# Two blocks made into one: operand jobs and attention of a transformer kernel

**Profiler page.** How to read it: one execution, slowest core, us unless ns; L and a number is a source line. 1 busy time by engine, 2 the same in 40 slices (tenths; PEclk the granted TensorE clock), 3 DMA queues, 4 the chain that set the end, 5 groups by cost and what they waited for, 6 DMA issues and landing times. The chain is left out here.

```text
span 4665.3 us, 87336 instructions
## 1 busy us (share of the span) xinstructions
PE 3651.0 (78%) x33692; PEld 1696.6 (36%) x33692; DVE 3073.2 (66%) x6261; ACT 2513.9 (54%) x3319; POOL 748.4 (16%) x736
## 2 busy tenths in 40 slices
PE   5999999957775886768865887768866788658879
PEld 2555555524532223322323223322233223232236
DVE  4666666653356984589655994569845895569931
ACT  3555555533244783457642774447834576427733
POOL 2434343320112001300013001120013000130000
PEclk9999999978887997979977998879978899769979
DMA  1000000012124211422124221242114221242201
GB/s 53 5 10 5 10 5 1 1 53 83 30 71 110 48 38 60 111 54 45 33 65 120 45 47 34 72 109 45 38 62 113 51 51 27 65 120 48 49 20 32
DMA packets 239654, 237.58 MB, mean 51 GB/s; under 512 B 23854, under 2 KB 210314, under 8 KB 238090
## 3 DMA queue, kind: packets, MB, share of 16 engines
q1 hardware_dynamic: 239242, 231.91, 19.1%
HBM read 137.55 MB, written 93.43 MB: 50 GB/s over the span
## 5 line engine op out<-in xcount | busy, mean ns | idle before, releaser
L1276 ACT ACTIVATE probs<-psum 128x1024 f32<-128x1024 f32 x1472 | 1498.1, 1026 | 423.3 <-PE psum L1210 406.2
L1291 DVE TENSOR_REDUCE mp<-psum 128x1 f32<-128x400 f32 (+1 forms) x3072 | 1602.5, 569 | 128.8 <-PE psum L1180 107.9
L1180 PE MATMUL psum<-kst,qst 57*128 57x400 bf16 (+1 forms) x3072 | 548.2, 353 | 345.7 <-DVE mp L1291 271.0
L1223 PE MATMUL psum<-probs,v_ctx 128*9 128x256 f32 (+1 forms) x9984 | 776.7, 384 | 0.0
L1210 PE MATMUL psum<-qst,kst 57*128 57x256 bf16 (+1 forms) x5888 | 595.4, 282 | 0.0
L799 DVE TENSOR_REDUCE mp<-psum 128x2 f32<-128x928 f32 (+1 forms) x256 | 287.3, 1122 | 304.2 <-PE psum L618 303.6
L312 POOL TENSOR_SCALAR rstd<-mv 128x2 f32<-128x2 f32 x84 | 19.1, 227 | 2784.7 <-DVE mv L338 2784.5
L1210 PEld LDWEIGHTS psum<-qst,kst 57*128 57x128 bf16 (+1 forms) x5888 | 180.0, 97 | 603.8 <-issue 557.5
L1304 DVE TENSOR_REDUCE nm<-psum 128x2 bf16<-128x512 f32 x448 | 289.4, 693 | 125.0 <-PE psum L1187 112.3
L1180 PEld LDWEIGHTS psum<-kst,qst 57*128 57x128 bf16 x3072 | 152.2, 94 | 560.2 <-DVE mp L1291 404.5
L747 ACT ACTIVATE probs<-psum 128x1024 f32<-128x1024 f32 (+1 forms) x256 | 248.3, 970 | 160.6 <-PE psum L644 154.6
(11 more groups left out here) (199 smaller groups left out, 4619.0 us busy)
## 6 DMA issues: line engine op xcount, KB each, us to landing
kst<-k_ctx_parts SPq DMA_DIRECT2D x192, 350.2 KB
qst<-q_parts SPq DMA_DIRECT2D x416, 56.0 KB
k_ctx_parts<-hi_layers SPq DMA_DIRECT2D x72, 300.0 KB, 4.0
k_ctx_parts<-mid_layers SPq DMA_DIRECT2D x72, 200.0 KB, 3.4
kst<-k_self_parts SPq DMA_DIRECT2D x192, 56.0 KB
q_parts<-hi_layers SPq DMA_DIRECT2D x24, 384.0 KB, 2.6
l_moe_w<-in_L_w SPq DMA_DIRECT2D x32, 256.0 KB, 2.7
W<-in_layers SPq DMA_DIRECT2D x7, 1155.0 KB
```

Of the source, the lines that this page charges most:

```text
L1180: mm = pe.matmul(psum[:, bank(n + hh), 0:cut[c + 1] - cut[c]], qst[rows, r, j, qt * P:(qt + 1) * P], kst[rows, r, j, cut[c]:cut[c + 1]], s ...
L1223: mm = pe.matmul(psum[VW * c:VW * c + VC, AB, 0:S], v[0:n, b, t, 4 * quad + c, :], probs[0:n, m % NP, (2 * hh + j) * S:(2 * hh + j + 1) * ...
L1276: act.activation(probs[0:n, s % NP, :], psum[0:n, slot(("step", s)):slot(("step", s)) + 2, :].rearrange("p a n -> p (a n)"), ACT.Exp, scal ...
L1291: dve.tensor_reduce(mp[:, u % 2, 2 * j + qt, hh, c:c + 1], psum[:, bank(n + hh), 0:cut[c + 1] - cut[c]], op=ALU.max, axis=AX.X).then_inc(m ...
```

**Starting point.**

- median of 3 runs: 4662.05 us (4660.34 to 4670.31)
- profiled execution, its own time and its span: 4667.31 us, 4665.3 us
- PE, DVE, ACT, POOL busy: 78%, 66%, 54%, 16%
- mean granted TensorE clock: 0.899
- one load `kst<-k_ctx_parts` (192 issued in the span), one load `qst<-q_parts` (416): 350.2 KB, 56.0 KB
- stores `k_ctx_parts<-hi_layers`, `<-mid_layers`, `q_parts<-hi_layers`, median from issue to landing: 4.0, 3.4, 2.6 us
- HBM read and written: 137.55 MB, 93.43 MB

**Computes.**

```python
for i in range(NL):                                  # NL = 6
    xn = _adaln(x, noise_emb, n1_w[i], n1_b[i])
    q, k, v = jnp.split(xn @ qkv_w[i].T, 3, axis=-1)
    q = _rope(q.reshape(B, L, H, HD))
    k = _rope(k.reshape(B, L, H, HD))
    v = v.reshape(B, L, H, HD)
    x = x + _attn(q, k, v, src_mask).reshape(B, L, D) @ so_w[i].T
    xn = _adaln(x, noise_emb, n2_w[i], n2_b[i])
    q = _rope((xn @ cq_w[i].T).reshape(B, L, H, HD))
    k = _rope((context @ ck_w[i].T).reshape(B, LC, H, HD))      # LC = 1601
    v = (context @ cv_w[i].T).reshape(B, LC, H, HD)
    x = x + _attn(q, k, v, ctx_mask).reshape(B, L, D) @ co_w[i].T
    ...
```

**Change tried.**

`make_operands` is gone, and its work is done in the block of `attention`, ahead of it on each engine. VectorE, GpSimd and ScalarE work through the jobs as before, without the values; on TensorE the jobs go round two pairs of PSUM banks in place of three. SyncE issues the loads of the first units (2 for a cross attention, 3 for a self attention) as soon as the stores of job `needed(u)` have been issued, and each load waits until the stores of the first `needed(u)` jobs have landed: 6 of 18 jobs for the first four units of a cross attention, 2 of 4 for the first eight of a self attention. The value matmuls stand on TensorE between the pairs of `max_first`, one ahead of each pair, and ScalarE copies them out there. Thirteen pairs of blocks are changed: the first attention and the two of each of six layers.

```diff
-    def make_operands(jobs, vjobs, par):
+    def attention(bufs, NK, k_dram, v, o_tok, jobs, vjobs, par, needed):
...
         mixA, mixB, tot, rest, hi, mid, lo = par
         parts = (hi, mid, lo)
-        steps = 2 * (NJ + 2)
-        late = min(NV, 5)
-        at = [v * 2 * NJ // (NV - late) for v in range(NV - late)] + [2 * NJ + 4 * v // late for v in range(late)]
-        v_after = [[v for v in range(NV) if at[v] == i] for i in range(steps)]
...
-                for j in range(NJ + 2):
-                    job = jobs[j] if j < NJ else None
-                    if job is not None:
-                        n, bank = job["n"], 2 * (j % JB)
-
-                        wait(pe, rotated, 2 * (j - JB + 1))
-                        pe.matmul(psum[:, bank, 0:n], job["w"], job["rhs"], start=True, stop=True).then_inc(straight_made, 1)
-                    for v in v_after[2 * j]:
-                        value(v)
-                    if job is not None and job["ws"] is not None:
-                        pe.matmul(psum[:, bank + 1, 0:n], job["ws"], job["rhs"], start=True, stop=True).then_inc(swapped_made, 1)
-                    for v in v_after[2 * j + 1]:
-                        value(v)
-
...
-    def attention(bufs, NK, k_dram, v, o_tok):
-
-
+        VBANKS = (7, 1, 3)
...
                     wait(sp, scored, KT * (u - RING + 1))
+                    for i in range(JB):
+                        wait(sp, parts_out[i], 16 * 3 * len(range(i, needed(u), JB)))
                     for hh in range(2):
...
-                for u in range(LOADS_AHEAD):
+                first = list(range(LOADS_AHEAD))
+                for j, job in enumerate(jobs):
+                    n = job["n"]
+                    for part, done in enumerate((hi_done, mid_done, lo_done)):
+                        slots = [s for s in range(BIAS) if job["parts"][s] == part]
+                        step = slots[1] - slots[0] if len(slots) > 1 else 1
+                        src = parts[part][:, j % JB, 0:n].unsqueeze(1).to_broadcast([P, len(slots), n])
+                        sp.wait_ge(done, j + 1)
+                        sp.dma_start(job["dst"](slice(slots[0], slots[-1] + 1, step)), src).then_inc(parts_out[j % JB], 16)
+                    while first and j >= needed(first[0]):
+                        load(first.pop(0))
+                for u in first:
                     load(u)
                 for u in range(UNITS):
                     rows(u)
                     if u + LOADS_AHEAD < UNITS:
                         load(u + LOADS_AHEAD)
+                for i in range(JB):
+                    wait(sp, parts_out[i], 16 * 3 * len(range(i, NJ, JB)))
                 for h in range(2):
...
-                for u, g in max_first:
+                def value(i):
+                    xT, weights, tiles, dst, bias = vjobs[i]
+                    if i == 0:
+                        pe.wait_ge(acc_cleared, 1)
+                    else:
+                        pe.wait_ge(rotated, 2 * NJ)
+                    wait(pe, v_read, i - len(VBANKS) + 1)
+                    for t, (k, n) in enumerate(tiles):
+                        to = psum[0:n, VBANKS[i % len(VBANKS)], t * D:(t + 1) * D]
+                        mm = pe.matmul(to, xT[:, k:k + n], weights, start=True, stop=bias is None)
+                        if bias is not None:
+                            mm = pe.matmul(to, ones_row[0:1, 0:n], bias, start=False, stop=True)
+                    mm.then_inc(v_made, 1)
+
+                for j, job in enumerate(jobs):
+                    n, to = job["n"], 2 * (j % 2)
+                    wait(pe, rotated, 2 * (j - 1))
+                    pe.matmul(psum[:, to, 0:n], job["w"], job["rhs"], start=True, stop=True).then_inc(straight_made, 1)
+                    if job["ws"] is not None:
+                        pe.matmul(psum[:, to + 1, 0:n], job["ws"], job["rhs"], start=True, stop=True).then_inc(swapped_made, 1)
+                for i, (u, g) in enumerate(max_first):
                     if g == 0 and u - 1 in turn_first:
                         turn_max(u - 1)
+                    if i < NV:
+                        value(i)
                     max_pair(u, g)
+                pe.wait_ge(v_read, NV)
...
+                for j in range(NJ):
+                    high(j)
+                    if j >= 1:
+                        middle(j - 1)
+                value(0)
+                middle(NJ - 1)
+                for i, (u, g) in enumerate(max_first):
+                    if g == 0 and u - 1 in turn_first:
+                        rows(u - 1)
+                    if 1 <= i < NV:
+                        value(i)
                 for u in turn_first:
-                    rows(u)
+                    if ("max", u + 1, 0) not in [("max", *x) for x in max_first]:
+                        rows(u)
...
                 dve.memset(psum[:, AB, 0:S], 0.0).then_inc(acc_cleared, 1)
+                for j, job in enumerate(jobs):
+                    n, frm = job["n"], 2 * (j % 2)
+                    dve.wait_ge(straight_made, j + 1)
+                    wait(dve, total_made, j - JB + 1)
+                    if job["ws"] is None:
...
+                remainder(NJ - 1)
                 for u, g in max_first:
                     max_pair(u, g)
...
+    def self_jobs(u):
+
+        return 2 * (u // QUADS // 2 + 1)
...
-        make_operands(jobs, vjobs, par)
-        attention(bufs, S, k_first_d, v_self, o_tok)
+        attention(bufs, S, k_first_d, v_self, o_tok, jobs, vjobs, par, needed=self_jobs)
...
-            make_operands(jobs, vjobs, par)
-            attention(bufs, SC, k_ctx_d, v_ctx, o_tok)
+            attention(bufs, SC, k_ctx_d, v_ctx, o_tok, jobs, vjobs, par, needed=lambda u: NTOK // 512 + 4 * (u // QUADS + 1))
```

More of the change, by code:

```diff
@@ L1057, in make_operands @@
-        clear()
-    def attention(bufs, NK, k_dram, v, o_tok):
+        VBANKS = (7, 1, 3)
         kst, qst, probs, mp, nm, oT, rec, zeros, srow = bufs
@@ L1266, in copy_o, with middle, value, high @@
                     act.activation(oT[:, u % 2, :], psum[:, AB, 0:S], ACT.Copy).then_inc(o_copied, 1)
+                def middle(j):
+                    n = jobs[j]["n"]
+                    act.wait_ge(rest_done, j + 1)
+                    act.activation(mid[:, j % JB, 0:n], rest[:, j % JB, 0:n], ACT.Copy).then_inc(mid_done, 1)
+                def value(i):
+                    _, _, tiles, dst, _ = vjobs[i]
+                    act.wait_ge(v_made, i + 1)
+                    act.activation(dst, psum[0:tiles[0][1], VBANKS[i % len(VBANKS)], 0:len(tiles) * D].rearrange("k (t h e) -> k t h e", t=len(tiles), h=H),
+                                   ACT.Copy).then_inc(v_read, 1)
+                def high(j):
+                    n = jobs[j]["n"]
+                    act.wait_ge(total_made, j + 1)
+                    wait(act, parts_out[j % JB], 16 * 3 * (j // JB))
+                    act.activation(hi[:, j % JB, 0:n], tot[:, j % JB, 0:n], ACT.Copy).then_inc(hi_done, 1)
+                for j in range(NJ):
[9 more added lines that the diff above has]
+                        value(i)
                 for u in turn_first:
-                    rows(u)
+                    if ("max", u + 1, 0) not in [("max", *x) for x in max_first]:
+                        rows(u)
                 for s in range(LAST + 1):
@@ L1319, in normalise, with remainder @@
                                       o[:, :, :, 0:HD], rec[:, u % 2, :, :].unsqueeze(3).to_broadcast([P, QT, 4, HD]), ALU.mult).then_inc(max_read, 1)
-                dve.memset(psum[:, AB, 0:S], 0.0).then_inc(acc_cleared, 1)
+                def remainder(j):
+                    n = jobs[j]["n"]
+                    dve.wait_ge(hi_done, j + 1)
+                    wait(dve, lo_done, j - JB + 1)
+                    dve.tensor_tensor(rest[:, j % JB, 0:n], tot[:, j % JB, 0:n], hi[:, j % JB, 0:n], ALU.subtract).then_inc(rest_done, 1)
+                dve.memset(psum[:, AB, 0:S], 0.0).then_inc(acc_cleared, 1)
+                for j, job in enumerate(jobs):
[3 more added lines that the diff above has]
+                    if job["ws"] is None:
+                        dve.tensor_scalar(mixA[:, j % JB, 0:n], psum[:, frm, 0:n], job["bias"], None, ALU.add).then_inc(rotated, 2)
+                    else:
+                        of = lambda a: a.rearrange("p (b s) -> p b s", s=job["cos"].shape[2])
+                        dve.tensor_tensor(of(mixA[:, j % JB, 0:n]), of(psum[:, frm, 0:n]), job["cos"], ALU.mult).then_inc(rotated, 1)
+                        dve.wait_ge(swapped_made, j + 1)
+                        dve.tensor_tensor(of(mixB[:, j % JB, 0:n]), of(psum[:, frm + 1, 0:n]), job["sin"], ALU.mult).then_inc(rotated, 1)
+                    if j >= 1:
+                        remainder(j - 1)
+                remainder(NJ - 1)
                 for u, g in max_first:
@@ L1329, in _, with last_part @@
                         normalise(turn_o_at[s])
+            @block.gpsimd
```

(21 more changed lines are left out.)

**Forecast.** The prediction took latency to bound each of thirteen boundaries: last stores land, block closes, then the first unit loads. Savings of 6 x 7 + 7 x 3.5, about 66 us, rounded down to 62, gave 4600 us, range 4560 to 4645.

**Outcome.** The kernel now needs 1.1% less time.

The changed kernel takes 4613.45 us (median of 4 runs, 4604.55 to 4618.05), the kernel before 4663.47 us beside it. The ratio is 0.9888 with a 95% interval of 0.9869 to 0.9908: 50 us, or 1.1%, less. The profiled execution has a span of 4616.3 us at a mean granted clock of 0.911.

What follows compares the result with a forecast made beforehand.

Steps and rivals of the forecast that it cites:

- three losses: Given back: 5.5 us for loads under the jobs and 3.5 us for values per cross attention, 1 us for values per self attention.
- the shortening of the two gaps: Before the first maxima: nearly all 14.3 us saved in a cross attention, 4.5 us in a self attention.
- The loads under the jobs: Cross attention's jobs, near their stores' limit: two units, 1.62 MB, need 7.4 us at 218 GB/s, of which 5.5 counted.
- The value out of the way of the first job: Cross attention: the first value leaves the place between the first job's two matmuls, saving about 1.7 us.
- Values between the maxima of a cross attention: Values enter a phase bound by VectorE; TensorE makes them slower at the lower clock: 3.5 us lost.
- the clock's rise: Cross attention's maxima: TensorE, busy without a break, should be at the higher clock after some 4 us.
- the strongest way to a slower kernel: Low clock through the maxima, loads at 7.4 us, two banks costing 5 us, self attentions saving nothing: about 4727 us; slower 0.09.
- Values in the self and the first attention: Values in each of these seven attentions cost 1 us, taken off the 4.5 us saved.
- the 66 us of the prediction's terms: Whole kernel: 6 x 7 us for cross attentions plus 7 x 3.5 us for the others, rounded down to 62.

**Why the prediction was right, and where some of its terms were off.**

It said that the time falls because the first units' loads come under the jobs, with three losses, and gave 4600 us (4560 to 4645). Measured were 4613.45 us.

**The main cause: the first load no longer waits for the last store.** In a cross attention VectorE waited 14.4 us between the last remainder and the first maximum, in a self attention 11.3 us; after the change it is 0 and 5.9 us. When the first units were loaded only after all stores, all else as in the changed kernel, the gaps were 12.8 and 9.9 us and the kernel took 4669.29 us, no faster than the one before (ratio 1.0005, 0.9995 to 1.0014). Making one block of two is worth 1.6 us of the cross attention's gap and 1.4 us of the self attention's, and the longer maxima spend that again: from start to last output, in that kernel, a cross attention took 376.2 us (377.1 before), a self attention 95.9 (95.2 before). The prediction put the shortening of the two gaps at 14.3 and 4.5 us; it measured 14.5 and 5.4.

**The loads under the jobs: sized a little low.** The prediction said that the stores are near the limit of the DMA engines and that 1.62 MB of loads cost 5.5 us, 7.4 at most. They cost 7.0 us: the jobs took 51.2 us when no unit was loaded under them, 58.2 us with two and 55.3 us with one (59.8 us with two units and three pairs of banks). The windows of the jobs in the changed kernel (window, length, busy PE, PEld, DVE, ACT, POOL; clock, DMA share, GB/s) show where:
```profile
1400.00:1410.00 10.00, 5.08 (x13) 2.27 (x14) 5.76 (x11) 2.89 (x6) 7.05 (x8) 1.00 0.87 206
1410.00:1420.00 10.00, 1.37 (x4) 0.43 (x3) 1.27 (x3) 0.96 (x2) 1.61 (x2) 0.81 0.92 220
1420.00:1430.00 10.00, 9.67 (x26) 5.32 (x26) 6.42 (x13) 3.86 (x8) 8.36 (x9) 0.68 0.86 245
```
From 1410 to 1420 us every engine is nearly idle and DMA is 92% busy. SyncE is not what holds them up; its queue and ScalarE's, at that place:
```profile
1407.69 0.51 SPq L1027 DMA_DIRECT2D qst<-zeros  x1
1408.56 0.38 SPq L1041 DMA_DIRECT2D k_ctx_parts<-hi_layers  x1
...
1411.66 1.47 SPq L1041 DMA_DIRECT2D k_ctx_parts<-hi_layers  x1
1419.14 0.36 SPq L1041 DMA_DIRECT2D k_ctx_parts<-mid_layers  x1
```
```profile
1407.59 0.54 ACT L1194 ACTIVATE hi_layers<-tot_layers 128x400 bf16<-128x400 f32 x1 [3.18 <-DMA k_ctx_parts<-lo_layers]
1408.03 0.52 ACT L1182 ACTIVATE mid_layers<-rest_layers 128x400 bf16<-128x400 f32 x1
1418.16 0.54 ACT L1194 ACTIVATE hi_layers<-tot_layers 128x401 bf16<-128x401 f32 x1 [9.60 <-DMA k_ctx_parts<-lo_layers]
```
SyncE has issued the ten loads by 1408.2 us and all that was ready by 1413.1 us, and then has nothing to issue. ScalarE waits for a set of buffers whose stores were issued behind the loads. A high part's store, which took at most 4.9 us from issue to landing before, takes up to 9.3 us (all such stores of an execution, in the kernel before and then in the changed one):
```profile
DMA to landing us min/median/max: 2.5/3.6/4.9
...
DMA to landing us min/median/max: 2.5/3.4/9.3
```
With three sets of buffers the jobs cannot run over that, and VectorE, GpSimd and TensorE stop behind ScalarE. The Trainium skill, page "DMA: Bandwidth & Descriptors", section "Queues, rings and completion order", states: "On each SDMA engine descriptors are consumed in ring order". By that, stores issued by the same engine as the loads start behind them. The trace agrees, with its 9.3 us, but it does not tell this order from a mere sharing of DMA engines that are 92% busy; loads issued from another engine were not tried.

**The value out of the way of the first job: near what was said.** The prediction gave 1.7 us for the value that no longer stands between the first job's two matmuls. With the values out of the jobs and no early loads the jobs took 51.2 us in place of 53.4, 2.2 us less; no run moved that one value alone. Together with the loads the jobs are 4.8 us longer; two pairs of PSUM banks in place of three have no part in it, as the kernel with three pairs took 4612.64 us, the same.

**Values between the maxima of a cross attention: right in size, at 3.4 us for 3.5, with the clock's rise too early.** PE's timeline in the changed kernel shows the lower clock first and the higher one after 1447 us:
```profile
1444.60 2.08 PE L1133 MATMUL psum<-W,ctxT 128*128 128x128 f32 x8
1446.61 0.49 PE L1068 MATMUL psum<-kst,qst 57*128 57x400 bf16 x2
1447.03 1.16 PE L1133 MATMUL psum<-W,ctxT 128*128 128x128 f32 x8
1448.12 0.34 PE L1068 MATMUL psum<-kst,qst 57*128 57x400 bf16 x2
```
A value and a pair take 2.4 us at the lower clock and 1.4 us at the higher, where VectorE needs 1.1 to 1.2 us for a pair. The granted clock was 0.80 over the first 24 us of the maxima, 0.50 before the change; the windows of the changed kernel and of the one before:
```profile
1437.43:1461.43 24.00, 21.01 (x122) 14.73 (x123) 16.97 (x34) 8.36 (x17) 1.83 (x2) 0.80 0.16 51
...
1449.72:1473.72 24.00, 10.36 (x42) 2.39 (x42) 20.38 (x40) 0.59 (x1) 0.00 (x0) 0.50 0.16 35
```
With the values back between the jobs this stretch was 53.6 us, at a clock of 0.50 in its first 24 us: it is then VectorE that bounds it, and TensorE's clock does not matter. The prediction had the higher level some 4 us into the stretch. In the changed kernel the first pair at the higher level came 8.3 to 10.7 us after the first maximum, in the six layers, so more values ran at the lower level than it thought. It mattered little: with the first units loaded only after all stores the rise came 3.9 to 6.6 us after the first maximum, and the stretch was 56.5 us in place of 56.9. The prediction gave no sum for its 3.5 us, so that the size came out is in part luck. What it named as the strongest way to a slower kernel, a clock that stays low through the maxima, did not happen in the cross attentions.

**Values in the self and the first attention: mis-sized, and most of the miss.** The prediction took 1 us for the values in each of these seven attentions. The stretch of maxima grew by 2.4 us in the self attentions and by 6.5 us in the first one, whose values have bias matmuls as well. TensorE has stood idle for 10 us while the loads land, and makes the values at the lower clock (granted 0.50 from 1288.6 to 1302 us), each right ahead of a pair:
```profile
1292.10 1.16 PE L1133 MATMUL psum<-W,xnT 128*128 128x128 f32 x4
...
1293.19 0.61 PE L1075 MATMUL psum<-kst,qst 57*128 57x256 bf16 x4
...
1293.73 1.22 PE L1133 MATMUL psum<-W,xnT 128*128 128x128 f32 x4
1293.85 1.29 DVE L1244 TENSOR_REDUCE nm<-psum 128x2 bf16<-128x512 f32 x2 [2.29 <-PE psum L1075]
...
1294.89 0.61 PE L1075 MATMUL psum<-kst,qst 57*128 57x256 bf16 x4
```
VectorE waits 2.29 us for the pair at 1293.19 us. The self attention saved 2.1 us and not 3.5, the first one 1.7 and not 3.5: 6 x 1.4 + 1.8 = 10 us of the 16 us between the 66 us of the prediction's terms and the 50 us measured. It had rounded its 66 us down to 62, which hid 4 of them. With the values back between the jobs the maxima of the first attention took 25.3 us in place of 29.9, and those of a self attention 24.3 in place of 25.8 (23.4 in both before the change). So the values cause 4.6 of the 6.5 us and some 1.5 of the 2.4 us (this stretch of a self attention was 25.0 to 26.0 us in the other kernels with the values between the maxima); the rest is open. The self attentions' last stretch also grew by 1.0 us; it was 46.7 us in the kernel with three pairs of banks and 48.5 us with one unit loaded early, whose values stand alike, so that much is a difference between executions.

In sum a cross attention, in the mean of the first five, gained 14.5 us in the gap and paid 4.8 us in the jobs and 3.4 us in the maxima: 6.4 us with the rounding, for 7 predicted (6.0 over all six).

**What to carry to other kernels.**

Where a store, a load behind it and a first use follow each other at a boundary, the latency of the two transfers is the cost, and joining the blocks without moving the load up gains nothing (12.8 of 14.4 us stayed). A load moved under a stretch that is bound by its own stores is paid roughly by its bytes (4.1 us for the first 0.81 MB, 2.9 us for the second), so move up only the unit that is used first: with one unit in place of two the same kernel took 4594.62 us in place of 4613.45. Where an idle engine's extra work is best put has to be read for each stage: with the value matmuls back between the jobs the whole kernel took 4599.23 us in place of 4613.45, and the first attention took 5.3 us less. In the long attention that kernel was no better (372.2 against 370.7 us), and 2.1 us of its time was a gap that comes of the two banks chosen for the values; other banks were not tried, nor the two gains together.

**What the runs showed of the hardware.**

A stop of 9 us in the jobs was no fault of the engine that issues the DMAs or of the number of buffers in PSUM: stores issued behind 1.62 MB of loads in one queue landed after up to 9.3 us in place of 4.9, at 220 GB/s and a DMA share of 0.92. TensorE, busy for 1.37 of the 10 us, had its granted clock fall with it, from 1.00 to 0.81 and 0.68 in the next windows of 10 us; in the same layer it was 0.85 over all the jobs, and 0.95 in the kernel that loads the first units only after all stores and has no such stop. That the maxima begin at the lower level, with 2.08 us for a value that takes 1.16 us at the higher one, is not the stop's doing alone: in the kernel before, without such a stop, the clock was 0.50 there too.
